# Forward w of the loop from pixels to modes: 128 columns as weights in place of two times 64

## The chip, the cores and the metric

The kernel runs on one core of a Trainium2 chip. The metric is the device time of one execution in microseconds (us); the time of a kernel is the median of its runs. TensorE (PE, with its weight loads shown apart as PEld), VectorE (DVE), ScalarE (ACT), GpSimd (POOL) and SyncE (SP) each work through their own list of instructions and wait for each other on semaphores.

## The reference, cut to what matters

The network takes 64 images of 64 x 64 pixels. Its first part is a Fourier neural operator of four layers; after it come a small state-space block and a mixture of experts, which the change does not touch.

```python
def _spectral_conv(x, w):                       # M1 = M2 = 20 kept modes
    x_ft = jnp.fft.rfft2(x, norm='ortho')
    out = jnp.einsum('bixy,ioxy->boxy', x_ft[:, :, :M1, :M2], w.astype(x_ft.dtype))
    ...
    return jnp.fft.irfft2(out_ft, s=(H, W), norm='ortho')
x = coords @ fc0_w + fc0_b
for sw, cw, cb in ((sw0, cw0, cb0), (sw1, cw1, cb1), (sw2, cw2, cb2), (sw3, cw3, cb3)):
    x1 = _spectral_conv(x, sw)
    x2 = jnp.einsum('bchw,oc->bohw', x, cw) + cb[None, :, None, None]
    x = _gelu(x1 + x2)
```

All data are float32.

## The kernel before, in words

The Fourier transforms are matrix products with tables of cosines and sines (`tabs`; `f_h2` along the image's height, `f_w2` along its width). A layer runs as a "front" (`pe_front`: from modes to pixels), and, for the first three layers, a "back" (`pe_back`: from the new pixels to the modes of the next layer), then the mixing of channels (`pe_mix`). The pixels of a layer go out to HBM in the front and are read back in the back stage.

`pe_back` works on 16 groups of four images (`q`), two pairs of images (`p`) in each. One turn of its loop on TensorE is, in this order: forward h of group q (`pe_forward_h`, three rounds n = 5, 6, 7: 48 products into `ps_q`, 80 into `ps_p`, with pixels `px_buf` as weights); the turning of group q+1 (`pe_turn`, line 529: 64 transposes of 64 x 128 blocks, n = 0 to 3, half of them into `ps_q`, half into `ps_p`); and forward w of group q+1 (`pe_forward_w`, into `ps_q`, with `h_w` as weights; `a_w[p]` is one half of `h_w`). The loop runs 16 times in each of three stages, so forward w runs 48 times. In the name of a tile `tabs,h_w` the first is the table that streams, the second the weights.

A product of `mm` (line 120) is one MATMUL in the program; the trace shows each float32 product as two weight loads and two matmuls, and a transpose as one of each. The 128 x 128 array is used in pieces: the weights' rows (64 here, half x = 0 or 1) say which rows of it, the 64 or 128 columns which columns.

VectorE and ScalarE copy what a round leaves in PSUM to SBUF (`back_out`; DVE the half 0, ACT the half 1): `forward_h_out` (line 585) into `h_w`, `turn_out` (line 542) into `px_buf`, `forward_w_out` (line 565) into `modes`. TensorE waits for these copies by `evicted(pe, l, q, n)`, for the bank that it writes next. The order is written out by hand; no planner is involved. SP loads the next group's pixels (line 634).

Of the kernel before, what the change touches and what calls it, by code (L numbers as in the profile page):

```python
# [15 lines left out]
KXI = KEPT // 4  # L16
# [14 lines left out]
def build_kernel(nc, t, out):  # L31
    with ExitStack() as ctx:
# [55 lines left out]
        f_h2, f_w2, g_h2 = tabs[:, 128:168], tabs[:, 168:248], tabs[:, 376:440]  # L88
# [12 lines left out]
        a_w = (h_w[:, 0:1280], h_w[:, 1280:2560])  # L101
# [17 lines left out]
        def mm(pe, *a, **k):  # L119
            return pe.matmul(*a, skip_group_check=True, **k)  # L120
# [9 lines left out]
        def settle(pe):  # L130

            pe.sem_inc(s["pe_waited"], 1)
# [197 lines left out]
        SLOT = [BANK[2 * n:2 * n + 2] for n in (2, 3, 0, 1)]  # L330
# [175 lines left out]
        def evicted(pe, l, q, n):  # L506

            pe.wait_ge(s["e_dve"], back_step(l, q, n))
            pe.wait_ge(s["e_act"], back_step(l, q, n))
# [34 lines left out]
        def pe_forward_w(pe, l, q):  # L544

            evicted(pe, l, q, 0)
            settle(pe)
            for k in range(KXI):
                for p in range(2):
                    for r in range(2):  # L550
                        for to in (0, 64):
                            for x in range(2):
                                a = 128 * (KXI * r + k) + to
                                last = mm(pe, SLOT[0][x][to:to + 64, 200 * p + 40 * k:200 * p + 40 * k + 40],
                                          a_w[p][64 * x:64 * x + 64, a:a + 64],
                                          f_w2[64 * x:64 * x + 64, 40 * r:40 * r + 40],
                                          start=(r == 0), stop=(r == 1))
            last.then_inc(s["pe_e"], 1)

        def forward_w_out(eng, copy, l, q, x):  # L560
# [27 lines left out]
        def pe_back(pe, l):  # L588

            pe.wait_ge(s["s3_dve"], TURNS * (l + 1))  # L590
            pe.wait_ge(s["s3_act"], TURNS * (l + 1))
            pe.wait_ge(s["x_ready"], X0 + 128 * (l + 1))
            pe_turn(pe, l, 0, 0)
            pe_turn(pe, l, 0, 1)
            with pe.Fori(0, QUADS) as q:
                pe_forward_h(pe, l, q)
                pe_turn(pe, l, q + 1, 0)
                pe_turn(pe, l, q + 1, 1)
                pe_forward_w(pe, l, q + 1)
# [882 lines left out]
```

## Time and profile before

| what | value |
|---|---|
| median of 3 runs | 1919.27 us (1916.45 to 1919.42) |
| profiled execution | 1916.59 us, of which its span is 1914.8 us |
| TensorE busy | 1698.5 us, 89% of the span |
| weight loads busy | 1317.9 us, 69% |
| VectorE, ScalarE busy | 1082.3 us, 1055.7 us |
| mean granted TensorE clock | 0.955 of full |

The span runs from the first to the last instruction that was profiled; the profiled execution's own time has 1.8 us around it. Matmuls overlap each other, so the busy time of TensorE says that something was in flight, not how fast it went. A weight load's duration is that of one load; up to four loads, in different pieces of the array, are under way at once.

### The profile page before, as it was taken

The page shows a single profiled execution, that of the slowest core. Times are in us where ns is not written, and L with a number is a line of the kernel's source. Part 1 is how long each engine was busy: PE and PEld are TensorE (multiplying, and loading weights), DVE is VectorE, ACT ScalarE, POOL GpSimd, SP SyncE. Part 2 cuts the span into 40 slices and gives each one's busy share as a digit, 9 for nine tenths or more (in the row PEclk, how much of TensorE's full clock was granted, in tenths as well). Part 3 has the DMA queues.
Part 4 walks back from the last instruction along what each step waited for, and adds up shares of the span by engine and source line. Part 5 has one row for each costly group of instructions (what it writes and reads, how often), then busy time and mean ns, then how long its engine had stood idle before and what let it go on. Part 6 is the DMA issues. An engine that isn't in the chain of part 4 may idle for free.

```text
span 1914.8 us, 152102 instructions
## 1 busy us (share of the span) xinstructions
PE 1698.5 (89%) x69122; PEld 1317.9 (69%) x69122; DVE 1082.3 (57%) x1709; ACT 1055.7 (55%) x1932; POOL 491.0 (26%) x661
## 2 busy tenths in 40 slices
PE   5799999997999989979998899799999995777695
PEld 5678878996788789968887899688865452333242
DVE  2556664554566645546665455466640006999658
ACT  1367774443677744436776354377777785333312
POOL 6133345001333430013335200133320001355100
PEclk8899998998999999999999999899999997999798
DMA  5545566665799966658999556399986560000000
GB/s 115 107 168 193 192 232 225 237 238 140 282 356 356 355 226 233 243 145 326 352 354 349 198 222 255 140 332 353 356 319 217 205 225 0 1 0 0 0 1 22
DMA packets 92570, 395.76 MB, mean 207 GB/s; under 512 B 29776, under 2 KB 46288, under 8 KB 46544
## 3 DMA queue, kind: packets, MB, share of 16 engines
q1 hardware_dynamic: 74064, 260.43, 39.7%
q10 hardware_dynamic: 18432, 134.23, 18.1%
q8 instruction: 61, 1.00, 0.2%
q14 instruction: 13, 0.11, 0.0%
HBM read 256.21 MB, written 138.41 MB: 206 GB/s over the span
## 4 chain that ended last, share of the span: by engine, by line
PE 77%; DVE 11%; issue 6%; DMA 2%; ACT 2%; POOL 0%; DVEq 0%; SPq 0%; POOLq 0%; ACTq 0%
PE ps_p L120 33%; PE ps_q L120 29%; PE ps_q L366 5%; DVE z_buf L959 4%; PE ps_q L529 3%; PE ps_p L529 3%; DMA xt_scratch<-px_buf 2%; DVE px_buf L956 2%; PE ps_p L871 1%; PE ps_p L833 1%; ACT px_buf L468 1%; PE ps_q L149 1%; DVE px_buf L1020 1%; DVE yt L377 0%; DVE px_buf L1010 0%
## 5 line engine op out<-in xcount | busy, mean ns | idle before, releaser
L344 POOL COPY t_in<-modes 128x200 f32 (+1 forms) x264 | 134.3, 541 | 988.5 <-PE ps_q L366 506.9
L399 DVE COPY z_buf<-ps_q 128x512 f32<-128x512 f32 x384 | 242.1, 684 | 222.1 <-PE ps_q L120 222.0
L377 DVE COPY yt<-ps_q 64x320 f32<-64x320 f32 x528 | 255.1, 483 | 96.0 <-PE ps_q L366 90.5
L120 PE MATMUL ps_q<-tabs,yt 64*40 64x64 f32 x16384 | 268.7, 222 | 27.2 <-issue 12.2
L468 ACT ACTIVATE px_buf<-ps_p 128x512 f32<-128x512 f32 x512 | 264.5, 603 | 38.2 <-PE ps_p L120 35.5
L120 PE MATMUL ps_p<-tabs,z_buf 40*64 40x64 f32 x16384 | 272.4, 221 | 9.8 <-issue 9.8
L377 ACT COPY yt<-ps_q 64x320 f32<-64x320 f32 x528 | 222.6, 422 | 103.8 <-PE ps_q L366 99.3
L120 PEld LDWEIGHTS ps_q<-tabs,yt 64*40 64x40 f32 x16384 | 252.4, 117 | 34.5 <-issue 34.5
L120 PEld LDWEIGHTS ps_p<-tabs,z_buf 40*64 40x64 f32 x16384 | 254.0, 135 | 19.1 <-issue 10.4
L366 PEld LDWEIGHTS ps_q<-tabs,t_in 64*128 64x128 f32 x2640 | 95.9, 140 | 123.0 <-issue 123.0
L120 PE MATMUL ps_p<-tabs,px_buf 64*64 64x40 f32 (+1 forms) x8448 | 138.3, 229 | 13.4 <-issue 13.4
L399 ACT COPY z_buf<-ps_q 128x512 f32<-128x512 f32 x128 | 74.9, 585 | 123.9 <-PE ps_q L120 123.9
L120 PEld LDWEIGHTS ps_p<-tabs,px_buf 64*64 64x64 f32 (+1 forms) x8448 | 132.7, 138 | 15.2 <-issue 15.2
L120 PE MATMUL ps_q<-tabs,h_w 64*64 64x40 f32 x7680 | 122.9, 227 | 3.8 <-issue 3.7
L366 PE MATMUL ps_q<-tabs,t_in 64*128 64x64 f32 x2640 | 113.9, 230 | 12.7 <-POOL t_in L348 12.7
L120 PEld LDWEIGHTS ps_q<-tabs,h_w 64*64 64x64 f32 x7680 | 117.0, 135 | 7.3 <-issue 4.0
L1175 POOL TENSOR_TENSOR px_buf<-px_buf 128x1024 f32<-128x1024 f32 x32 | 76.6, 2392 | 89.3 <-DVE z_buf L959 89.2
L120 PE MATMUL ps_q<-px_buf,fc 128*32 128x128 f32 (+1 forms) x1536 | 93.4, 391 | 3.2 <-ACT px_buf L468 2.2
L348 POOL TENSOR_SCALAR t_in<-t_in 128x200 f32<-128x200 f32 x132 | 94.3, 715 | 0.1
L1116 ACT ACTIVATE px_buf<-px_buf,w_raw 128x1008 f32<-128x1008 f32 x32 | 36.4, 1136 | 101.2 <-DVE px_buf L964 92.1
L585 DVE COPY h_w<-ps_p 128x480 f32<-128x480 f32 x96 | 55.1, 574 | 61.9 <-PE ps_p L120 61.9
L120 PE MATMUL ps_q<-tabs,px_buf 64*64 64x40 f32 x4608 | 79.8, 230 | 11.2 <-DVE marks L606 2.9
(213 smaller groups left out, 2431.9 us busy)
## 6 DMA issues: line engine op xcount, KB each, us to landing
px_buf<-xt_scratch SPq DMA_DIRECT2D x182, 1024.0 KB, 6.0
xt_scratch<-px_buf ACTq DMA_DIRECT2D x128, 1024.0 KB, 4.8
z_buf<-xt_scratch SPq DMA_DIRECT2D x48, 1024.0 KB, 5.8
w_raw<-in_sw SPq DMA_DIRECT2D x16, 400.0 KB, 10.2
px_buf<-in_x SPq DMA_DIRECT2D x4, 768.0 KB, 9.0
xr_scratch<-z_buf SPq DMA_DIRECT2D x2, 768.0 KB, 7.9
xr_scratch<-g_b SPq DMA_DIRECT2D x2, 768.0 KB, 8.9
z_buf<-xr_scratch SPq DMA_DIRECT2D x64, 24.0 KB
```

The source lines that it names most:

```text
L120: return pe.matmul(*a, skip_group_check=True, **k)
L344: nc.gpsimd.tensor_copy(turned[:, 0, :, :, r], src[:, :, :, r]).then_inc(s["t_in_ready"], 1)
L348: nc.gpsimd.tensor_scalar(turned[:, 1, :, :, 1], turned[:, 0, :, :, 0], -1.0, None, ALU.mult).then_inc(s["t_in_ready"], 1)
L366: last = pe.transpose(SLOT[v][r][:, 64 * k:64 * k + 64], t_in[rows, c:c + 128], ident[rows, rows])
L377: last = copy(dst[:, :, v].rearrange("p o (r x) -> p o r x", r=2), src[:, 16 * e:16 * e + 16, :, 0:KEPT // 2])
L399: return copy(z_px.rearrange("p (w o) -> p w o", o=CH)[:, :, c:c + 8], SLOT[half][e].rearrange("p (w o) -> p w o", o=8))
L468: nc.scalar.activation(xt_new[p][:, 512 * bank:512 * bank + 512], P_BANK[bank], ACT.Gelu).then_inc(s["x_ready"], 1)
L529: last = pe.transpose(dst, xt_b[p][rows, c:c + 128], ident[rows, rows])
L585: return copy(a_w[e].rearrange("p (m c) -> p m c", c=CH)[:, :, c0:c0 + cs], SLOT[n % 4][e][:, 0:40 * cs].rearrange("p (c m) -> p m c", m=40))
L956: V.tensor_tensor(scan_in[:, r], du[:, r], src[:, :], ALU.mult).then_inc(s["bu_done"], 1)
L959: V.tensor_tensor_scan(scan_h[:, r], decay[:, r], scan_in[:, r], 0.0, ALU.mult, ALU.add).then_inc(s["scan_done"], 1)
L1175: nc.gpsimd.tensor_tensor(y_t[:, r], y_t[:, r], hc[:, r], ALU.add).then_inc(s["y_added"], 1)
```

## The change

`pe_forward_w` did, for each of 5 blocks of modes, 2 pairs of images and 2 parts (r), four products of 64 columns as weights: two halves of the columns (`to`) for each half of the rows (`x`). It now does two products of 128 columns, one for each half of the rows. The table that streams (40 columns), the results and their places in PSUM are the same. The products of one call fall from 80 to 40.

```diff
             for k in range(KXI):
                 for p in range(2):
                     for r in range(2):
-                        for to in (0, 64):
-                            for x in range(2):
-                                a = 128 * (KXI * r + k) + to
-                                last = mm(pe, SLOT[0][x][to:to + 64, 200 * p + 40 * k:200 * p + 40 * k + 40],
-                                          a_w[p][64 * x:64 * x + 64, a:a + 64],
-                                          f_w2[64 * x:64 * x + 64, 40 * r:40 * r + 40],
-                                          start=(r == 0), stop=(r == 1))
+                        for x in range(2):
+                            a = 128 * (KXI * r + k)
+                            last = mm(pe, SLOT[0][x][:, 200 * p + 40 * k:200 * p + 40 * k + 40],
+                                      a_w[p][64 * x:64 * x + 64, a:a + 128],
+                                      f_w2[64 * x:64 * x + 64, 40 * r:40 * r + 40],
+                                      start=(r == 0), stop=(r == 1))
             last.then_inc(s["pe_e"], 1)
```

TensorE's list at the end of the loop of the first back stage, as a difference (the shape is that of the result; `L529` are the transposes of the turning, `L595` and `L594` the end of the loop):

```order
 L529 MATMUL ps_p<-tabs,px_buf 128x2x32 x16
 L508 REGISTER_ALU
-L120 MATMUL ps_q<-tabs,h_w 64x40 x80
-L595 REGISTER_ALU
-L595 COMPARE_AND_BRANCH
+L120 MATMUL ps_q<-tabs,h_w 128x40 x40
+L594 REGISTER_ALU
+L594 COMPARE_AND_BRANCH
```

Nothing moves; one row of 80 products becomes one of 40, and the same in the loops of the other two back stages. All other rows of all engines differ in line numbers alone.

## Rows read from the trace of the kernel before

**Rows 1.** The page: parts 1 and 4 (chain that ended last).

```profile
PE 1698.5 (89%) x69122; PEld 1317.9 (69%) x69122; DVE 1082.3 (57%) x1709; ACT 1055.7 (55%) x1932; POOL 491.0 (26%) x661
...
PE 77%; DVE 11%; issue 6%; DMA 2%; ACT 2%; POOL 0%; DVEq 0%; SPq 0%; POOLq 0%; ACTq 0%
```

**Rows 2.** Windows view, first and last back stage: busy us by engine, PEclk, DMA, GB/s.

```profile
292.40:436.70 144.30, 139.88 (x7524) 136.03 (x7528) 77.29 (x126) 67.58 (x126) 20.02 (x15) 0.97 0.63 239
...
1050.00:1200.50 150.50, 139.26 (x7528) 135.24 (x7531) 77.25 (x126) 67.45 (x127) 15.66 (x12) 0.98 0.62 233
```

**Rows 3.** Chain of waits, 352 to 371 us: shares by line; start, duration, what.

```profile
by line: PE ps_q L120 48.1%; PE ps_p L120 27.0%; PE ps_q L529 12.7%; PE ps_p L529 10.7%; issue 1.6%
...
357.53 2.47 PE ps_q L120 x160
360.00 0.15 issue
...
366.31 2.47 PE ps_q L120 x160
```

**Rows 4.** Timeline of the same loop turn: start, duration, engine, count [idle before].

```profile
355.27 1.11 PEld L529 LDWEIGHTS ps_q<-tabs,px_buf 64*128 64x128 f32 x32
...
356.27 1.12 PEld L529 LDWEIGHTS ps_p<-tabs,px_buf 64*128 64x128 f32 x32
...
357.25 1.28 DVE L542 COPY px_buf<-ps_p 128x512 f32<-128x512 f32 x2
357.46 2.42 PEld L120 LDWEIGHTS ps_q<-tabs,h_w 64*64 64x64 f32 x160
...
360.12 1.52 PEld L120 LDWEIGHTS ps_q<-tabs,px_buf 64*64 64x64 f32 x96 [0.24 <-issue]
...
360.17 0.63 DVE L565 COPY modes<-ps_q 128x400 f32 x1 [1.65 <-PE ps_q L120]
361.51 2.46 PEld L120 LDWEIGHTS ps_p<-tabs,px_buf 64*64 64x64 f32 x160
```

**Rows 5.** Groups by form, PEld, 352.9 to 361.6: busy us, mean ns.

```profile
L120 PEld LDWEIGHTS ps_q<-tabs,h_w 64*64 64x64 f32 x160 | 2.4, 135 | 0.1
...
L529 PEld LDWEIGHTS ps_q<-tabs,px_buf 64*128 64x128 f32 x32 | 1.1, 139 | 0.1
```

**Rows 6.** Groups by form, PEld, 55.3 to 62.5 (`pe_lift`), then its timeline.

```profile
L120 PEld LDWEIGHTS ps_p<-h_w 60*128 60x128 f32 x22 | 2.1, 187 | 1.8 <-issue 1.7
...
55.26 0.19 PEld L120 LDWEIGHTS ps_p<-h_w 60*128 60x128 f32 x2 [0.24 <-issue]
```

**Rows 7.** Timeline, PEld, 1829.5 to 1832: products of line 871, transposes of line 849.

```profile
1829.87 0.30 PEld L871 LDWEIGHTS ps_p<-w_raw,px_buf 128*128 128x128 f32 x2 [0.84 <-issue]
1830.40 0.19 PEld L871 LDWEIGHTS ps_p<-w_raw,px_buf 128*128 128x128 f32 x1 [0.24 <-issue]
...
1831.26 0.14 PEld L849 LDWEIGHTS ps_q<-tabs,px_buf 128*128 128x128 f32 x1 [0.24 <-issue]
```

**Rows 8.** Windows view: granted clock (PEclk) where rows 4, 6 and 7 lie.

```profile
352.90:361.70 8.80, 8.65 (x498) 8.42 (x492) 4.92 (x8) 4.29 (x8) 0.00 (x0) 1.00 0.64 246
1829.50:1832.00 2.50, 2.50 (x13) 1.13 (x8) 0.00 (x0) 1.87 (x2) 0.00 (x0) 1.00 0.00 0
55.30:62.50 7.20, 7.20 (x42) 3.77 (x40) 5.74 (x10) 4.89 (x10) 0.00 (x0) 1.00 0.97 255
```

**Rows 9.** Chain, 1844 to 1850: 512 columns stream in each matmul.

```profile
1845.26 3.43 PE ps_q L862 x8
```

**Rows 10.** Timeline, PEld, front stage: weights of 40 rows, 64 columns; 64 columns stream.

```profile
153.58 2.01 PEld L120 LDWEIGHTS ps_p<-tabs,z_buf 40*64 40x64 f32 x128
```

**Rows 11.** Windows view, start of the first back stage: granted clock third from the end.

```profile
297.30:300.60 3.30, 1.39 (x84) 1.27 (x80) 0.66 (x1) 0.56 (x1) 3.12 (x3) 1.00 0.09 35
300.80:304.00 3.20, 3.16 (x60) 3.19 (x61) 2.17 (x4) 1.90 (x4) 3.08 (x3) 0.50 0.02 5
```

**Rows 12.** Timeline, PEld, 300 to 309: one half of the turning there.

```profile
300.81 1.81 PEld L529 LDWEIGHTS ps_q<-tabs,px_buf 64*128 64x128 f32 x32
```

## The prediction

> **What bounds the kernel now.** I read the page first. TensorE is busy for 89% of the span, and the chain of work that ended last lies on it for 77% [rows 1]. Busy TensorE is no limit in itself, so I went to the stretch that the change touches. The windows view shows the three back stages, 144 us (the first) to 150 us (the last), as stretches in which TensorE and its weight loads are busy nearly throughout, while VectorE and ScalarE are busy about half the time [rows 2]. The chain of waits over two turns of the loop holds TensorE alone: its lines 120 and 529 and 1.6% of issue [rows 3]. Forward w is a piece of 2.47 us in it, and the next one begins 8.78 us later (357.53 to 366.31 [rows 3]), so whatever forward w gains or loses is gained or lost in full, 48 times (3 stages of 16 turns).
>
> Behind TensorE nothing is late. VectorE waited 1.65 us for forward w's result before it could copy it [rows 4]. The copies on which the next forward h waits, those of the turning's last round, end at 357.25 + 1.28 = 358.53, while that forward h begins at 360.12 [rows 4]. The pixel loads have room too (DMA share 0.64 [rows 8]), and a longer forward w gives them more.
>
> What bounds forward w itself is the question. Its 160 loads go in rounds of four, one for each quarter of the array. They take 2.42 us with 135 ns for one [rows 4, 5], so 39 further rounds take 2.42 - 0.135 = 2.285 us: **58.6 ns a round**. A matmul that streams 512 columns costs 3.43 / 8 = 0.429 us [rows 9], 0.84 ns a column, so 40 columns are 34 ns. The round is longer than its streaming; the weight load, or the issuing of instructions, sets it.
>
> **The change, term by term.** Forward w now has 40 products, so 80 loads of 64 rows and 128 columns. Only two fit side by side, and it stays at 40 rounds. So the whole change rests on one price: what a round costs with weights of 128 columns in place of 64.
>
> The trace of before has no product of exactly this form in a tight stream. The nearest rows are these:
> - The lift's products have weights of 60 rows and 128 columns, in the same two halves of the array: one load is 187 ns against 135, so 52 ns more for 64 columns more [rows 5, 6]. Its loads come in pairs that both lie within 0.19 us, so the two halves load side by side [rows 6].
> - Line 871's products, 128 x 128: two loads one behind the other with nothing to cover them cover 0.30 us, one alone 0.19 us, so the second began 0.11 us after the first [rows 7].
> - The turning has the very shape, 64 x 128, but transposes: 139 ns a load [rows 5], and 32 loads in 1.11 us [rows 4], so (1.11 - 0.139) / 15 = 65 ns a round of two. Line 849's transposes of 128 x 128 also load in 0.14 us where line 871's products of the same shape take 0.19 us [rows 7].
>
> All of these ran at the full clock, 2.4 GHz (1.00 [rows 8]). The load of a transpose is thus cheaper than that of a product with as many columns, and forward w does products: I price by the first two rows. By the durations a round becomes 58.6 + 52 = 110.6 ns; by the 0.11 us between two bare loads, about 110. I take **111 ns**.
>
> The Trainium skill, page "TensorE: Matmul & The Clock Gate", section "LDWEIGHTS (loading the stationary operand)", has the load's time grow with the columns alone, columns divided by 1.2 in ns: as an estimate 53 ns for 64 and 107 for 128, which by the same rounds would make the change cost 40 x 53 = 2.1 us a turn. The trace agrees for products and disagrees for transposes, whose 128 columns fit into rounds of 65 ns; had I priced by those, the change would cost next to nothing (a rival below).
>
> Forward w's loads then take 39 x 111 + 187 = 4.52 us in place of 2.42: **+2.10 us a turn**.
>
> Two smaller terms, at the seams. Between two stretches of one form the next loads begin before the last have ended: 356.27 against 355.27 + 1.11 = 356.38, so 0.11 us early. From the turning to forward w, where the array changes from 64 x 128 pieces to 64 x 64, they begin 0.07 us late (357.46 against 357.39). That seam costs about 0.18 us and goes away, because both sides now have 128 columns. The change of form moves to the seam from forward w to forward h, where the loop's branch already leaves 0.24 us idle [rows 4], against 0.13 us early at the seam inside forward h (361.51 against 361.64). Either the two add up (0.24 + 0.18, nothing gained in all), or the branch hides behind a forward w that consumes instructions at half the pace and only the change of form is left (another 0.17 us gained). So between 0 and -0.35 us; I take **-0.2 us**, since an engine that lags longer gives its sequencer more time to pass the branch.
>
> Sum: 2.10 - 0.2 = 1.90 us a turn, x 48 = **+91 us**. Bounds: a round of 107 with -0.35 gives 1.59 us, +76 us; a round of 115 with 0 gives 2.25 us, +108 us. No other term has a price: the copies read the same bytes, the semaphores are the same, and the 40 instructions fewer in the loop body lie behind a busy engine. The profiled execution took 1916.6 us (span 1914.8 and 1.8 around it), so it would be 2008. The median of the runs is 2.7 us higher, so I forecast **2010 us**.
>
> **The rivals.**
>
> *Weights cost what the turning's cost* (chance 0.08). If the cheap load belongs to the 64 x 128 pieces and not to transposing, a round is 65 ns: 39 x 65 + 139 = 2.67 us, +0.25 - 0.2 = +0.05 us a turn, 1921 us (1914 to 1931 by the seams' bounds). For it: same shape, same data path. Against it: the lift's 187 ns in the same pieces.
>
> *Paid by the instruction: faster* (0.07). 160 loads in 2.42 us and the front's 128 loads in 2.01 us, with other rows and another number of streamed columns [rows 10], are both about 15 ns each. If that is a price for each instruction issued, 80 of them take 80 x 15 = 1.2 us, -1.2 us a turn and some at the seams: 1860 us. If instead the loads hide and streaming binds, a round is 34 ns and some 5 of overhead, 39 x 39 + 187 = 1.71 us, -0.9 us with the seam, 1876 us. The decision falls at (2.42 + 0.2 - 0.187) / 39 = 62 ns a round: below it the change is faster. Against: the turning's 65 ns a round of two is 32 ns a load, twice the supposed price, and that already has the cheap load. The Trainium skill, page "TensorEngine Tiling (Array Packing)", section "Instruction Overhead", says that a matmul has an overhead of about 60 cycles, so that one column costs as much as 60; by that rule 40 columns are at the floor, the count alone matters and half as many products halve the time. The round of 58.6 ns is compatible with it, the lift's longer load is not.
>
> *The clock falls too* (0.13). Forward w keeps the same streaming but spreads it over twice the time, so the array multiplies less per us. The granted clock did fall in this stage where TensorE had been busy for 1.39 of 3.30 us: to 0.50, 1.2 GHz, in the next stretch [rows 11]. A half of the turning took 1.81 us there [rows 12] against 1.11 at full clock [rows 4]. If each loop turn loses as much on both halves, 1.4 us, that is 67 us on top: 2077 us; in half of the turns 2044. For it: the rows just named. Against it: there the engine was idle, here it never is.
>
> *The two halves load one after the other* (0.02): a round of 222 ns, +6.2 us a turn, 2215 us. The lift's pairs within 0.19 us speak against it.
>
> **How the numbers follow.** The forecast, weight loads of 128 columns with the clock kept, has chance 0.70 and its own range 1995 to 2027. With it alone the range would leave out 0.30; extended upward through the clock's loss in some to all of the turns, and a little downward for a load priced between the lift's and the turning's, 1985 to 2080 holds about 0.8. A difference of 0.2%, 4 us, is about what a measurement here can tell from no change. Slower: 0.70 + 0.13 + 0.02 + 0.03 of the turning's price = 0.88. Same: 0.04 of it. Faster: 0.07 and 0.01 of it, 0.08.
>
> **What would show it.** In the profile after, one stretch of 80 loads for forward w, form 64*128, about 187 ns each and 4.5 us in all; the loop turn 10.7 us instead of 8.8; forward h and the turning as before; VectorE's wait before it copies `modes` up from 1.65 us to nearly 4; the back stages about 30 us longer each. A load of 140 ns and a stretch of 2.7 us would show the first rival, a stretch of 1.2 to 1.7 us the second; a PEclk well below 0.97 in the back stages the third. The seam after forward w shows the small term: 0.07 us idle if the branch is hidden, 0.4 if it adds. What would make the forecast wrong is a tight stream in which a product's load of 128 columns costs less than the lift's long matmuls let it show.

## The result, and the profile after

The changed kernel takes 2113.08 us (median of 4 runs, 2095.51 to 2119.99) where the kernel before, run beside it, takes 1919.35 (1916.45 to 1921.83): **1.0996 times the time [1.0926, 1.1066]**, 10% slower. The forecast was 2010 us with a range of 1985 to 2080; the sign is as forecast, the loss is a little more than twice its size and outside the range.

The profiled execution took 2119.99 us. From its page: busy time by engine, the granted clock in 40 slices, the chain that ended last, and the group of forward w's loads (busy, mean ns | idle before).

```profile
PE 1928.6 (91%) x65282; PEld 1548.6 (73%) x65282; DVE 1082.2 (51%) x1709; ACT 1056.4 (50%) x1932; POOL 491.3 (23%) x661
...
PEclk8899978877999877778999777779998999799898
...
PE 81%; DVE 10%; issue 5%; DMA 2%; ACT 1%; POOL 0%; POOLq 0%; DVEq 0%; SPq 0%; ACTq 0%
...
L120 PEld LDWEIGHTS ps_q<-tabs,h_w 64*128 64x128 f32 x3840 | 258.6, 215 | 0.0
```

The chain is TensorE's more than before (81% against 77% [rows 1]) and the other engines do the same work in the same time. What is new is in the clock's row: three stretches of 7s and 8s. The windows view shows that they are the back stages. First the kernel before, with each stage cut from the first weight load of its turning to its end, some us wider than in [rows 2] (the granted clock is the third number from the end):

```profile
287.90:439.20 151.30, 146.02 (x7744) 141.87 (x7744) 81.11 (x132) 70.63 (x132) 24.27 (x19) 0.96 0.65 240
669.10:821.60 152.50, 144.70 (x7744) 140.54 (x7744) 81.18 (x132) 70.53 (x132) 19.68 (x15) 0.97 0.65 238
1046.60:1202.90 156.30, 143.92 (x7744) 139.68 (x7744) 80.73 (x132) 70.22 (x132) 18.88 (x15) 0.98 0.62 236
```

The changed kernel, cut in the same way:

```profile
285.10:502.60 217.50, 213.24 (x6464) 210.52 (x6464) 81.05 (x132) 70.42 (x132) 24.29 (x19) 0.78 0.48 172
723.90:953.00 229.10, 223.84 (x6464) 220.57 (x6464) 80.84 (x132) 70.33 (x132) 19.41 (x15) 0.74 0.46 163
1175.30:1402.70 227.40, 223.28 (x6464) 220.09 (x6464) 80.95 (x132) 70.37 (x132) 19.17 (x15) 0.74 0.42 162
```

The three sum to 460.1 us before and 674.0 after, +214 where the span grew by 2118.2 - 1914.8 = 203. So all of the loss lies here (outside the stages the span is 11 us shorter), and the granted clock, which was 0.96 to 0.98, is 0.74 to 0.78.

Inside a stage there are two kinds of loop turn. Here is one of the first kind, in the timeline of the weight loads (start, duration, engine, form, count); it answers to [rows 4].

```profile
356.46 1.12 PEld L529 LDWEIGHTS ps_p<-tabs,px_buf 64*128 64x128 f32 x32
357.47 4.58 PEld L120 LDWEIGHTS ps_q<-tabs,h_w 64*128 64x128 f32 x80
362.10 1.49 PEld L120 LDWEIGHTS ps_q<-tabs,px_buf 64*64 64x64 f32 x96
363.49 2.43 PEld L120 LDWEIGHTS ps_p<-tabs,px_buf 64*64 64x64 f32 x160
366.00 1.11 PEld L529 LDWEIGHTS ps_q<-tabs,px_buf 64*128 64x128 f32 x32
...
368.01 0.23 PEld L120 LDWEIGHTS ps_q<-tabs,h_w 64*128 64x128 f32 x2
```

Forward w's 80 loads take 4.58 us, forward h's 96 and 160 and the turning's 32 what they took before, to 0.03 us [rows 4], and the next forward w begins 10.54 us after the first (368.01 - 357.47). The groups by form of this stretch (357.4 to 389.1, three such turns) have the mean of one load:

```profile
L120 PEld LDWEIGHTS ps_q<-tabs,h_w 64*128 64x128 f32 x240 | 13.7, 188 | 0.0
```

A turn of the second kind, 33 us later, in the same view:

```profile
401.20 5.57 PEld L120 LDWEIGHTS ps_q<-tabs,h_w 64*128 64x128 f32 x80
406.85 2.65 PEld L120 LDWEIGHTS ps_q<-tabs,px_buf 64*64 64x64 f32 x96
409.36 3.39 PEld L120 LDWEIGHTS ps_p<-tabs,px_buf 64*64 64x64 f32 x160
412.84 1.11 PEld L529 LDWEIGHTS ps_q<-tabs,px_buf 64*128 64x128 f32 x32
413.84 1.13 PEld L529 LDWEIGHTS ps_p<-tabs,px_buf 64*128 64x128 f32 x32
414.85 1.31 PEld L120 LDWEIGHTS ps_q<-tabs,h_w 64*128 64x128 f32 x21
```

It lasts 13.65 us (401.20 to 414.85), 3.1 more. Forward w lost 1.0 (5.57 against 4.58) and forward h 2.1 (406.85 to 412.84, 5.99 us, against 362.10 to 366.00, 3.90); the turning lost nothing. Of the 48 turns, counted from turning to turning, 35 take 13.62 to 13.70 us and three 10.55, all in the stretch shown above; the rest lie where a stage starts or the one kind passes into the other (12.1 to 18.8). The windows view says what differs:

```profile
357.40:367.90 10.50, 10.50 (x406) 10.37 (x403) 4.89 (x9) 4.25 (x9) 0.00 (x0) 1.00 0.51 200
...
378.50:389.10 10.60, 10.60 (x408) 10.47 (x406) 4.98 (x10) 4.35 (x9) 0.00 (x0) 1.00 0.53 198
...
389.10:412.00 22.90, 22.90 (x701) 22.69 (x696) 7.44 (x13) 6.33 (x12) 0.00 (x0) 0.78 0.47 183
...
401.20:404.50 3.30, 3.30 (x67) 3.30 (x64) 1.25 (x3) 0.88 (x2) 0.00 (x0) 1.00 0.75 281
405.00:411.00 6.00, 6.00 (x174) 5.92 (x178) 1.27 (x2) 1.16 (x2) 0.00 (x0) 0.50 0.40 165
412.00:418.00 6.00, 6.00 (x180) 5.91 (x173) 3.63 (x6) 3.10 (x6) 0.00 (x0) 1.00 0.41 149
```

The clock is at 1.00, 2.4 GHz, through the whole of the short turns. In the long one forward w begins at 1.00, its end and most of forward h run at 0.50, 1.2 GHz, and the turning is at 1.00 again. In every one of these rows TensorE is busy for the whole window, the 22.90 us around the fall included: the clock fell without an idle gap. Why the same work keeps the clock in three turns and loses it in 35 is not shown.

### The profile page after: what moved, and what is told of

It is laid out like the page before. It is cut to its first block, busy times and chain, and to the rows that moved or that the text cites. A ratio compares the mean times of both kernels' runs of the same rounds, so it can differ in the third digit from the quotient of the medians.

```text
span 2118.2 us, 144422 instructions
## 1 busy us (share of the span) xinstructions
PE 1928.6 (91%) x65282; PEld 1548.6 (73%) x65282; DVE 1082.2 (51%) x1709; ACT 1056.4 (50%) x1932; POOL 491.3 (23%) x661
## 4 chain that ended last, share of the span: by engine, by line
PE 81%; DVE 10%; issue 5%; DMA 2%; ACT 1%; POOL 0%; POOLq 0%; DVEq 0%; SPq 0%; ACTq 0%
PE ps_q L120 35%; PE ps_p L120 32%; PE ps_q L366 5%; DVE z_buf L958 3%; PE ps_q L529 3%; PE ps_p L529 3%; DVE px_buf L955 2%; DMA xt_scratch<-px_buf 1%; PE ps_p L870 1%; PE ps_p L832 1%; ACT px_buf L468 1%; PE ps_q L149 1%; DVE px_buf L1019 0%; DVE px_buf L1009 0%; PE ps_q L793 0%
## 5 line engine op out<-in xcount | busy, mean ns | idle before, releaser
L120 PE MATMUL ps_q<-tabs,h_w 64*128 64x40 f32 x3840 | 262.4, 304 | 0.0
L120 PEld LDWEIGHTS ps_q<-tabs,h_w 64*128 64x128 f32 x3840 | 258.6, 215 | 0.0
L120 PE MATMUL ps_p<-tabs,px_buf 64*64 64x40 f32 (+1 forms) x8448 | 182.1, 262 | 12.7 <-issue 12.7
L120 PEld LDWEIGHTS ps_p<-tabs,px_buf 64*64 64x64 f32 (+1 forms) x8448 | 177.8, 177 | 14.9 <-issue 14.8
L564 ACT COPY modes<-ps_q 128x400 f32 x48 | 29.6, 617 | 229.9 <-PE ps_q L120 229.9
L564 DVE COPY modes<-ps_q 128x400 f32 x48 | 29.5, 615 | 213.0 <-PE ps_q L120 213.0
L120 PE MATMUL ps_q<-tabs,px_buf 64*64 64x40 f32 x4608 | 128.9, 298 | 2.6 <-DVE marks L605 2.6
L120 PEld LDWEIGHTS ps_q<-tabs,px_buf 64*64 64x64 f32 x4608 | 122.1, 213 | 6.4 <-issue 3.1
L584 ACT COPY h_w<-ps_p 128x480 f32<-128x480 f32 x96 | 47.4, 494 | 116.5 <-PE ps_p L120 116.5
```

The lines of the kernel that those rows point to most:

```text
L564: return copy(dst, SLOT[0][x][:, 0:400].rearrange("p (p2 m) -> p m p2", p2=2))
L584: return copy(a_w[e].rearrange("p (m c) -> p m c", c=CH)[:, :, c0:c0 + cs], SLOT[n % 4][e][:, 0:40 * cs].rearrange("p (c m) -> p m c", m=40))
```

## The experiments

The theory formed from these rows: a longer weight load costs some 1.8 us a turn, and on top of it the clock falls because forward w, at the pace of its loads, streams little in each us. Against it stood that the loss belongs to the 64 x 128 weights or to the order of the products whatever streams, and that the granted clock is only a companion. Ratios below are to the kernel before, run in the same batch (medians 1918.2 to 1922.1 us), with the 95% interval.

### More streaming at the same weights

The weights stay 64 x 128, and each product streams 72 columns of the table in place of 40. The 32 more land where later products write their own values, for which the loop over `p` goes outside.

```diff
-for k in range(KXI):
-    for p in range(2):
+for p in range(2):
+    for k in range(KXI):
...
-last = mm(pe, SLOT[0][x][:, 200 * p + 40 * k:200 * p + 40 * k + 40],
+a, c = 128 * (KXI * r + k), 200 * p + 40 * k
+last = mm(pe, SLOT[0][x][:, c:c + 72],
-          f_w2[64 * x:64 * x + 64, 40 * r:40 * r + 40],
+          tabs[64 * x:64 * x + 64, 168 + 40 * r:240 + 40 * r],
```

> Weights of 128 columns as in the change, but each product streams 72 columns in place of 40 (the 32 more are table columns that a later product overwrites or nothing reads), with p as the outer loop. Theory A: the clock falls because forward w, paced by its weight loads (112 ns a round), streams too little in each round; 72 columns at 0.84 ns are 60 ns, still under the load, so the pace stays, the granted clock stays at about 0.97 in the back stages, every loop turn is 10.55 us as the undisturbed turns after the change, and the time is 1919 + 48 x 1.77 = about 2004 us. Theory B: the clock falls because of the wide loads, the halved number of products or the long stretch in one form with the turning; more columns change nothing and the time is 2095 to 2120 us, mean clock 0.88 to 0.90.

Measured: 1987.51 us (1984.65 to 1990.0), ratio 1.0344 [1.0309, 1.0378]. A kernel with 80% more streaming in forward w is **126 us faster** than the changed kernel (2113.1 - 1987.5). Its first back stage in the windows view, and forward w in the timeline:

```profile
286.20:463.60 177.40, 175.14 (x6464) 172.22 (x6464) 80.86 (x132) 70.26 (x132) 24.22 (x18) 0.97 0.57 208
```

```profile
352.89 4.58 PEld L120 LDWEIGHTS ps_q<-tabs,h_w 64*128 64x128 f32 x80
```

The clock is back at 0.97, the loads take the same 4.58 us as in an undisturbed turn, and the turns last 10.54 to 10.62 us, away from the starts of the stages. So the loads cost what is left over the kernel before, 67 us (1987.5 - 1920.7; the 85 us of the expectation are taken up below), and the clock the 126 us. The control is the new order of the loops with 40 columns:

```diff
-last = mm(pe, SLOT[0][x][:, c:c + 72],
+last = mm(pe, SLOT[0][x][:, c:c + 40],
-          tabs[64 * x:64 * x + 64, 168 + 40 * r:240 + 40 * r],
+          tabs[64 * x:64 * x + 64, 168 + 40 * r:208 + 40 * r],
```

> The changed kernel with p as the outer loop of forward w and nothing else: the order that the run with 72 columns needs. Both theories: as the changed kernel, 2095 to 2120 us, mean clock 0.88 to 0.90. If it is near 2004 us the order and not the columns keeps the clock.

Measured: 2113.87 us (2101.83 to 2128.15), 1.0996 [1.0922, 1.1071], the same as the changed kernel, with the clock at 0.75 in the loop (windows view, 320 to 440). The order of the products is worth nothing.

```profile
320.00:440.00 120.00, 119.81 (x3485) 118.41 (x3485) 42.69 (x70) 37.09 (x70) 0.00 (x0) 0.75 0.40 157
```

### The same with 56 and with 20 columns

The same edit with 56 columns (`c:c + 56`, the table from 168 to 224), and with 20 (`c:c + 20`, 168 to 188).

> As the run with 72 columns, with 56 columns streamed (47 ns in a round of 112). Theory A: forward w keeps its pace of 4.58 us; the clock is kept in all turns (about 1988 us, mean 0.95) or lost in some, between the 1988 us of 72 columns and the 2114 us of 40; it can't be slower than 2120 us. Theory B', that the overlap of columns with a later product and not their number kept the clock with 72: 56 columns overlap too, so about 1988 us as well; a time above 2050 us would speak against it.

Measured: 1987.05 us (1982.92 to 1990.55), 1.0365 [1.0343, 1.0386]; the turns last 10.56 to 10.61 in the loop. The windows view of it:

```profile
300.00:440.00 140.00, 139.77 (x5257) 137.85 (x5253) 65.57 (x107) 56.85 (x107) 10.68 (x8) 1.00 0.52 198
```

56 columns do what 72 do, to 0.5 us: as long as the clock is kept, the number of columns costs nothing, because the loads set the pace. What the expectation calls B' is not tested by this pair, as 56 columns overlap with later products just as 72 do; the kernel with 10 columns below, in which no product overlaps another's columns, tests it.

> As the changed kernel, p as the outer loop, with 20 of the 40 columns streamed (half of the modes' values are left out). Theory A: loads set the pace, so forward w is no shorter (4.58 us at full clock) though each matmul streams half; the clock is lost in every turn or for longer in each: 2110 to 2250 us. Theory I (time by streaming or by instruction): forward w shorter, time below 2050 us.

Measured: 2133.82 us (2129.48 to 2139.81), 1.1132 [1.1105, 1.1159]; the turns last 13.62 to 13.69, away from the starts of the stages, and none of them keeps the clock. The windows view, then forward w in the timeline, which takes 5.49 us with half of the columns, against 5.57 in the long turn above:

```profile
300.00:440.00 140.00, 139.94 (x4074) 138.62 (x4072) 51.50 (x84) 45.05 (x84) 10.76 (x9) 0.75 0.41 151
```

```profile
384.56 5.49 PEld L120 LDWEIGHTS ps_q<-tabs,h_w 64*128 64x128 f32 x80
```

Half of the streaming taken away makes the kernel 20 us slower than the one with 40 columns in the same order (2133.8 - 2113.9), not faster; some 14 of them are five turns in which that one kept the clock wholly or in part (four of 10.55 us, one of 12.10).

### How the load's price goes with the columns of the weights

Three kernels. Half of forward w wide (128 columns for `p` = 0, twice 64 for `p` = 1, 40 columns streaming), as a difference to the kernel before:

```diff
-for k in range(KXI):
-    for p in range(2):
+for p in range(2):
+    for k in range(KXI):
...
-for to in (0, 64):
+for to in ((0, 64) if p else (0,)):
     for x in range(2):
+        cols = 64 if p else 128
         a = 128 * (KXI * r + k) + to
-        last = mm(pe, SLOT[0][x][to:to + 64, 200 * p + 40 * k:200 * p + 40 * k + 40],
-                  a_w[p][64 * x:64 * x + 64, a:a + 64],
+        last = mm(pe, SLOT[0][x][to:to + cols, 200 * p + 40 * k:200 * p + 40 * k + 40],
+                  a_w[p][64 * x:64 * x + 64, a:a + cols],
...
```

> 128 columns as weights for the pairs p = 0 (20 products), two times 64 for p = 1 (40 products), p as the outer loop. The price of the loads alone is half of 2.10 us a turn, about +1.05, plus one change of form inside forward w (0.1 to 0.2) less what is gained at the seam with the turning (0.18): about +1.0 us, 1919 + 48 = 1967 us. Theory A with the clock lost only where the thin stretch is long (it is now 2.3 us): clock kept at about 0.95 in the mean, 1960 to 1975 us. If the loss goes with each wide product whatever its neighbours: half of the 194 us, 2016 us.

Measured: 1958.01 us (1948.51 to 1958.41), 1.0178 [1.0137, 1.0219]; turns 9.82 to 9.88 in the loop, 1.07 over the kernel before, somewhat more than half of the full change's 1.77 (forward h begins 0.24 us late here too, as in [rows 4]); the time is 2 us below what was expected. The clock is kept (windows view of the loop):

```profile
320.00:440.00 120.00, 117.85 (x5400) 115.15 (x5392) 59.79 (x98) 52.07 (x98) 0.00 (x0) 1.00 0.54 212
```

The kernel before with 48 of the 64 columns:

```diff
-last = mm(pe, SLOT[0][x][to:to + 64, 200 * p + 40 * k:200 * p + 40 * k + 40],
-          a_w[p][64 * x:64 * x + 64, a:a + 64],
+last = mm(pe, SLOT[0][x][to:to + 48, 200 * p + 40 * k:200 * p + 40 * k + 40],
+          a_w[p][64 * x:64 * x + 64, a:a + 48],
```

> The kernel before, each product of forward w with 48 of its 64 columns as weights (a quarter of the modes' values is left out). Theory L, the weight load sets the round of 58.6 ns: a load of 48 columns takes 13 ns less (0.83 ns a column for 16 fewer), the round falls to about 45 ns, forward w by 39 x 13 = 0.52 us, the time by 25 us to about 1894 us. Theory I, each instruction costs its issue: the number of instructions is the same, so 1919 us.

Measured: 1900.63 us (1897.62 to 1903.68), 0.9901 [0.9867, 0.9936]. The timeline:

```profile
326.88 1.89 PEld L120 LDWEIGHTS ps_q<-tabs,h_w 64*48 64x48 f32 x160
329.12 1.52 PEld L120 LDWEIGHTS ps_q<-tabs,px_buf 64*64 64x64 f32 x96 [0.34 <-issue]
```

With a mean load of 122 ns a round is (1.89 - 0.122) / 39 = 45 ns: even with 64 columns the round was set by the load, not by issuing. The branch at the loop's end now leaves 0.34 us idle where it left 0.24 [rows 4], which fits a faster forward w that hides less of it, and takes 5 of the 25 us that were expected (48 x 0.10); 20 are left. And 96 columns with 72 streaming:

```diff
-last = mm(pe, SLOT[0][x][:, 200 * p + 40 * k:200 * p + 40 * k + 40],
-          a_w[p][64 * x:64 * x + 64, a:a + 128],
+last = mm(pe, SLOT[0][x][0:96, c:c + 72],
+          a_w[p][64 * x:64 * x + 64, a:a + 96],
```

> Weights of 96 columns in place of 128 (a quarter of the modes' values is left out), 72 columns streamed, so that the clock is kept. Theory L: a load of 96 columns takes 27 ns less, the round is 85 ns (72 columns stream 60), forward w takes 39 x 85 + 163 ns = 3.48 us, 1.1 us less a turn than with 128: 1988 - 53 = about 1935 us. If the 64 x 128 form costs the same whatever the number of columns: 1988 us.

Measured: 1935.31 us (1931.64 to 1940.09), 1.0097 [1.0078, 1.0117], as expected from the load. Forward w in the timeline, and its form in the groups of 320 to 440:

```profile
331.62 3.49 PEld L120 LDWEIGHTS ps_q<-tabs,h_w 64*96 64x96 f32 x80
```

```profile
L120 PEld LDWEIGHTS ps_q<-tabs,h_w 64*96 64x96 f32 x1040 | 45.6, 162 | 0.0
```

Rounds by the same working: 45.3, 58.6, 85.3 and 112.6 ns for 48, 64, 96 and 128 columns, a straight line of 0.84 ns a column and 5 ns over. The Trainium skill, page "TensorE: Matmul & The Clock Gate", section "LDWEIGHTS (loading the stationary operand)", has the load's time as columns divided by 1.2; that is 40, 53, 80 and 107 ns, an estimate by the page which all four of these rounds follow with the same 5 ns on top.

### Thin streaming without the wide weights

If it is streaming, the clock must fall with weights of 64 columns too. The kernel before, with 10 of 40 columns in forward w and forward h:

```diff
-          f_w2[64 * x:64 * x + 64, 40 * r:40 * r + 40],
+          f_w2[64 * x:64 * x + 64, 40 * r:40 * r + 10],
...
-last = mm(pe, SLOT[n % 4][p][to:to + 64, 40 * (c - c0):40 * (c - c0) + 40],
-          xh[p][64 * b:64 * b + 64, 64 * c:64 * c + 64], f_h2[64 * b:64 * b + 64, :],
+last = mm(pe, SLOT[n % 4][p][to:to + 64, 40 * (c - c0):40 * (c - c0) + 10],
+          xh[p][64 * b:64 * b + 64, 64 * c:64 * c + 64], f_h2[64 * b:64 * b + 64, 0:10],
```

> The kernel before, all weights of 64 columns as they were, but forward w and forward h stream 10 of their 40 columns (three quarters of the modes' and of the half-transformed values are left out). Theory L, loads set the pace: at full clock a round stays at 58.6 ns and a turn of the loop at about 8.78 us although a quarter is streamed. Theory A, thin streaming lowers the clock with or without wide weights: the granted clock of the back stages falls below 0.9 and the time rises to 1990 us or more. If the clock falls only with weights of 128 columns: 0.95 and 1915 to 1922 us. If streaming sets the pace: turns shorter than 8.78 us, below 1900 us.

Measured: 2129.7 us (2127.04 to 2132.26), 1.1096 [1.1066, 1.1127]. The windows view of the loop and of two of its forward w, then these two in the timeline, the first at half clock, the second at full:

```profile
320.00:440.00 120.00, 119.12 (x4251) 117.60 (x4244) 44.94 (x70) 39.09 (x70) 0.00 (x0) 0.57 0.41 154
...
386.40:390.70 4.30, 4.30 (x164) 4.30 (x163) 0.69 (x1) 0.59 (x1) 0.00 (x0) 0.50 0.91 379
456.20:458.50 2.30, 2.30 (x160) 2.30 (x160) 0.69 (x1) 0.59 (x1) 0.00 (x0) 1.00 0.89 367
```

```profile
386.39 4.36 PEld L120 LDWEIGHTS ps_q<-tabs,h_w 64*64 64x64 f32 x160
...
456.13 2.42 PEld L120 LDWEIGHTS ps_q<-tabs,h_w 64*64 64x64 f32 x160
```

At full clock forward w takes the same 2.42 us with a quarter of the columns as in [rows 4], so streaming was covered by the loads there; at half clock the same loads take 4.36, so the clock is no mere companion of the time. A kernel that does less work, whose TensorE is busy for 119.12 of 120 us and whose weights nobody touched, loses 208 us (2129.7 - 1921.8). Wide weights are not needed for the fall, nor does it take overlapping columns for the number of them to matter. The Trainium skill, page "TensorE: Matmul & The Clock Gate", section "HAM oscillation — how this bites in real kernels", ties such falls to gaps in which TensorE waits; the rows disagree, as the clock of the changed kernel fell while the engine was busy for 22.90 of 22.90 us, and here it is at 0.57 with 0.88 us of idle time in 120. The rule that the prediction set against the load's price falls by the rounds above: by the Trainium skill, page "TensorEngine Tiling (Array Packing)", section "Instruction Overhead", the overhead of each matmul would have been the floor, and the rounds go with the weights' columns instead (45.3 ns with 48 and 58.6 with 64, for as many matmuls). That 10 streamed columns take as long as 40 fits both, and does not decide between them.

### Two that settled less

Is it the length of the thin stretch, or how much thin work there is in all? The changed kernel with forward w cut in two, its products of `p` = 0 between the halves of the turning (`pe_forward_w` takes `p` and waits for its bank with `p` = 0 alone, which is left out here):

```diff
...
 pe_turn(pe, l, q + 1, 0)
+pe_forward_w(pe, l, q + 1, 0)
 pe_turn(pe, l, q + 1, 1)
-pe_forward_w(pe, l, q + 1)
+pe_forward_w(pe, l, q + 1, 1)
```

> The changed kernel's 40 products of 128 x 40 columns, the 20 of the pairs p = 0 between the two halves of the turning, the 20 of p = 1 behind it: the same work, the thin stretch in two pieces of 2.3 us with 1.1 us of turning between. The first piece has to wait until the turning's first round is copied out of its bank, 0.3 to 0.5 us a turn. Theory A with the loss tied to a thin stretch that is long: clock kept as in the run that was half wide, 10.55 + 0.4 = 10.95 us a turn, about 2005 to 2012 us. If the loss is tied to the amount of thin work in a turn of the loop: at least the 2114 us of the changed kernel, with the wait up to 2135.

Measured: 2107.44 us (2096.27 to 2112.75), 1.0958 [1.0911, 1.1006]: between the two expectations and nearer to no effect. Of the 48 turns 26 take 11.1 us and 16 take 15.8; the other six lie at the starts of the stages. The windows view of the three stages, and in the timeline a second half of forward w that lost the clock and the next first half, which had it:

```profile
283.00:503.10 220.10, 209.61 (x6464) 205.35 (x6464) 83.02 (x132) 72.11 (x132) 24.08 (x19) 0.82 0.50 169
725.60:949.90 224.30, 214.15 (x6464) 209.44 (x6464) 82.92 (x132) 72.11 (x132) 19.18 (x15) 0.79 0.50 167
1174.00:1391.30 217.30, 206.77 (x6464) 202.40 (x6464) 82.84 (x132) 71.98 (x132) 19.41 (x15) 0.84 0.47 170
```

```profile
407.10 4.45 PEld L120 LDWEIGHTS ps_q<-tabs,h_w 64*128 64x128 f32 x40
...
419.11 2.30 PEld L120 LDWEIGHTS ps_q<-tabs,h_w 64*128 64x128 f32 x39 [0.48 <-issue]
```

The clock is at 0.79 to 0.84 where the changed kernel's stages have 0.74 to 0.78, so the cut brought part of it back. It also added 0.48 us of idle time a turn, 23 us in all, which hides most of the gain; so the kernel differs in two things from the changed one, and the question stays open.

The branch at the loop's end was to be priced by running two turns in one pass of the kernel before:

```diff
-with pe.Fori(0, QUADS) as q:
+with pe.Fori(0, QUADS // 2) as g:
+    for q in (2 * g, 2 * g + 1):
...
```

> The kernel before with TensorE's loop of the back stage unrolled by two (8 passes of two groups): the seam from forward w to forward h has the branch in every second turn only. After the change that seam left 0.05 us idle where before it left 0.24, so the branch is an exposed cost there. If it is 0.2 to 0.37 us, 24 branches fewer give 5 to 9 us: 1911 to 1915 us against 1920. If the longer loop body costs as much in loading code at the start of each stage as it gains: 1920 us.

Measured: 2391.65 us (2384.09 to 2397.0), 1.2458 [1.2435, 1.2481]: the expectation failed. The page's row of the instruction queue (packets, MB, share), and the chain of waits over 320 to 372:

```profile
q8 instruction: 268, 4.39, 0.8%
```

```profile
by line: issue 38.3%; PE ps_q L120 33.1%; PE ps_p L120 15.8%; PE ps_q L529 6.3%; PE ps_p L529 4.1%; DVE modes L565 2.4%; DVEq L565 0.2%
...
325.58 4.47 issue
...
342.98 4.67 issue
```

4.39 MB of instructions instead of 1.00, and pauses of 4 to 6 us in which the profile shows nothing that TensorE waits for. The queue's row over the same 52 us (320 to 372) has 13 packets here, and the kernel before has none in that window: the doubled body of the loop is fetched again as it runs.

```profile
q8 instruction: 13, 0.21, 2.0%
```

The clock fell too, to 0.76 over 320 to 440, and how much of the loss is the pauses and how much the clock is not told apart. The price of the branch alone was not measured by it.

## Why the prediction was wrong

**The load's price: right.** A load takes 188 ns (187 taken from the lift's), a round (4.58 - 0.188) / 39 = 112.6 ns (111 predicted), forward w 4.58 us (4.52). The rivals with the turning's cheap load, with payment by the instruction and with the halves one after another are out by this row, and the line through 48, 64, 96 and 128 columns says why. A load's record is longer than its round (188 against 112.6 ns, before 135 against 58.6), so the records of neighbouring rounds overlap: 160 x 135 ns in 2.42 us are nine at once on average, not the four for which the array has room, and a record's length alone is no pace.

**The seams: right in the way, small in size.** From the turning to forward w the loads now overlap by 356.46 + 1.12 - 357.47 = 0.11 us, where they came 0.07 late. Forward h begins at 362.10, 0.05 us after forward w's end at 362.05: that is the case in which the branch hides behind a lagging TensorE (0.07 predicted). Together 0.18 + 0.19 = 0.37 us won, where 0.2 was taken, and a touch beyond its bound of 0.35. The undisturbed turn is 10.55 us, +1.77, against the +1.90 of the sum.

**Nothing late behind TensorE: right.** VectorE waited 3.59 us for forward w before it copied, where it waited 1.65 [rows 4], and the chain holds TensorE alone. VectorE's row in the timeline, with the wait in brackets, and the shares by line of the chain of waits, 357 to 390:

```profile
362.31 0.65 DVE L564 COPY modes<-ps_q 128x400 f32 x1 [3.59 <-PE ps_q L120]
```

```profile
by line: PE ps_q L120 56.4%; PE ps_p L120 21.2%; PE ps_p L529 11.4%; PE ps_q L529 11.0%
```

**The sum of these: somewhat too high, with the clock kept.** Two kernels show that world, with 72 and 56 columns: 1987.5 and 1987.1 us, 67 to 69 over the kernel before of their batch, where 91 was forecast, and below the 1995 to 2027 that the prediction gave this case. The seams explain 6 of the 24 us (48 x 0.13). In the profiled execution with 72 columns the three stages, cut as above, take 177.4, 183.4 and 181.7 us, 82 more than before and near to 48 x 1.77 = 85, while the span grew by 73 (1988.2 - 1914.8). The 9 us between lie outside the stages, in code that the change doesn't touch and whose time varies by such amounts: it is some 1440 to 1455 us in eleven profiles (all but that of the doubled loop), and the first back stage begins in them between 283.0 and 290.3 us. The kernel before has one of the longest of these times, so a difference of the spans makes the change look cheaper than its stages do.

**The step that failed is the rival "The clock falls too"**, dismissed with "there the engine was idle, here it never is" and given a chance of 0.13. The mechanism was the one that its first sentence gives, the same streaming spread over twice the time; the argument against it took busy time for streaming. In the runs the clock fell with TensorE busy for 22.90 of 22.90 us, while it loaded wide weights behind which little streamed. The prediction had one row of a fall with an idle engine [rows 11], and no row said that idleness was what mattered; 56 columns against 40, with TensorE as busy in both (139.77 of 140 us and 119.81 of 120), show that it is not all that does. The trace of before has no fall of the other kind: ahead of each of its 28 falls TensorE had been idle for part of the time (busy for 3.71 of the last 5.00 us at most). So the sum had nothing for the clock, where the runs show 126 us.

**Its price was mis-sized as well**: 1.4 us a turn, put on the turning's two halves. The turning is at full clock in the long turns, 1.11 us; forward w pays 1.0 and forward h 2.1. 3.1 us in 35 turns are some 108 of the 126 us between the changed kernel and the one with 72 columns; the turns at the starts of the stages and in between have the rest. So even the case that was right in kind gave 2077 us where 2113 came out.

What stays open is how the chip weighs it: half as much thin work in a turn kept the clock (1.00), the full work in two pieces kept it in part (0.79 to 0.84 over the stages). And no kernel here beats the one before with all of its values.

## What to carry to other kernels

Fewer and wider weight loads are no gain where a round already goes at the pace of the load: here a round of four loads of 64 columns takes 58.6 ns and a round of two loads of 128 takes 112.6, so count the columns that load, not the instructions. A TensorE that is busy is no proof that the clock stays, where a change makes it load more and stream less in each us: give that case its own price, on the work behind the thin stretch too, since it runs at the lower clock. Where long loads cannot be avoided, streaming some columns more can be free and bring the clock back.

## What was not expected of the hardware

- The clock fell from 1.00 to 0.50 with TensorE busy throughout (22.90 of 22.90 us). 40 columns with 128-column weights, 20 with them, and 10 with 64-column weights lost it (0.74 to 0.78 over the stages, 0.75 and 0.57 over stretches of the loop), while 56 and 72 kept it (1.00 over the loop, 0.97 over the first stage).
- Useless work made the kernel faster: 72 columns streamed in place of 40, 2113.1 to 1987.5 us.
- At 0.50 the weight loads slow down: 160 loads of 64 columns took 4.36 us against 2.42.
- A loop body of TensorE twice as long cost 470 us (2391.7 against 1918.2 to 1922.1), with 4.39 MB of instructions fetched instead of 1.00 and a lower clock (0.850 against 0.955 in the mean).
